# Layer norms inside eleven stages: variance from the squares of both channel tiles on TensorE, GpSimd's sums of squares given up

## The chip, the cores and the metric

The kernel runs on one NeuronCore of one Trainium2 chip. The metric is device time in microseconds (us) of one execution; several executions are timed and the median is given. TensorE (PE in the profile, its weight loads PEld), VectorE (DVE), ScalarE (ACT), GpSimd (POOL) and SyncE (SP, which issues the DMAs) each run their own queue of instructions in order and wait for each other by semaphores.

## The reference, cut to what matters

A decoder of four layers works on x of 8 sequences x 256 tokens x 256 channels in float32. Each layer has a self-attention (or something in its place), a cross-attention to a context of 77 rows, and a feed-forward part (mixtures of experts). Each of the twelve parts is called in the same way:

```
def _layernorm(x, axis=-1, eps=1e-05):
    m = jnp.mean(x, axis=axis, keepdims=True)
    v = jnp.var(x, axis=axis, keepdims=True)
    return (x - m) / jnp.sqrt(v + eps)
...
    x = x + _L0_attn_ref(_layernorm(x, axis=-1), ...)
    x = x + _L0_xattn_ref(_layernorm(x, axis=-1), ctx_1024, ...)
    x = x + _L0_ffn_ref(_layernorm(x, axis=-1), ...)
...
```

So there are twelve norms ahead of parts, over 256 channels for each of 2048 tokens, and two more on the outputs of the feed-forward parts of layers 1 and 3.

## The kernel before

x is held transposed: channels lie on the 128 partitions in KT = 2 channel tiles, the 2048 tokens along the free dimension. A norm works on NCH = 4 chunks of CH = 512 tokens. The residual and the normed x stay in SBUF for the whole kernel (`x_residual`, `x_normed`); each of the twelve stages writes its result onto the residual, and only the last store leaves the core.

The first stage and the two norms of feed-forward outputs use the function `layernorm` (lines 165 to 310), which has a block of its own. The other eleven stages (L0_xattn, L0_ffn, L1_attn, L1_xattn, L1_ffn, L2_attn, L2_xattn, L2_ffn, L3_attn, L3_xattn, L3_ffn, in this order in time) carry their norm inside their own block through the class `Norm` (lines 313 to 415). What a norm of this class issues for each chunk c is this:

- DVE (chunks 0 and 1) or POOL (chunks 2 and 3, `later_pairs`) adds the two channel tiles of x (line 334).
- PE multiplies the sum by a 128x128 matrix of 1/256 and so has the mean in every partition of PSUM bank c (`means`, line 346).
- DVE subtracts it from x (`centre`, line 398) into `x_normed`.
- ACT squares the centred chunk, both channel tiles in one instruction (`squares`, line 380).
- POOL adds the two squared channel tiles (`pair_squares`, line 390).
- PE forms the variance (`variance`, line 353): for each of 4 tiles of 128 tokens, the 128x128 tile of the summed squares is the stationary operand and one column of 1/256 is the moving one, so the variances of 128 tokens come out in one PSUM column.
- ACT takes the root (line 374), DVE the reciprocal (`scale`, line 405), PE spreads it over the partitions by four transposes (`spread_scale`, line 360), DVE multiplies (line 414).

The order on PE is written out in `scales`: with V for `variance` and S for `spread_scale`, it is V0 V1 S0 V2 S1 V3 S2 S3. V(c) waits for the centring and for POOL's sum of chunk c, S(c) for the reciprocal. ACT's order is square 0, 1, 2, root 0, square 3, root 1, 2, 3. DVE's is reciprocal 0, then for each chunk the next reciprocal ahead of the multiplication.

Ahead of V0 the cross-attention stages put some matmuls of the context (line 521) between the means and the variances. Behind S3 comes the stage's own work: in L0_ffn, L2_ffn and L3_ffn the router's product (lines 1754 and 2557), which waits for all four normed chunks; in the others a product that waits for the first chunk alone or, in the cross-attention stages, more context matmuls that wait for none.

A float32 matmul appears in the trace as two records of PEld and two of PE, a float32 transpose as one of each. A V is thus 8 pairs of records, an S 4.

Of the kernel before, what the change touches and what calls it, by code (L numbers as in the profile page):

```python
# [6 lines left out]
ALU = mybir.AluOpType  # L7
# [7 lines left out]
P = 128  # L15
B, S, D = 8, 256, 256
T = B * S
KT = D // P
# [8 lines left out]
NCH = T // CH  # L27
# [285 lines left out]
class Norm:  # L313
    CT = CH // P

    def __init__(self, st, src, dst, square=None, pairs=None):
        self.core, self.nc, self.src, self.dst = st.core, st.nc, src, dst
        self.square = st.buf("square", [P, NCH, KT, CH]) if square is None else square
        both = st.buf("channel_tiles_added", [P, 2, NCH, CH]) if pairs is None else pairs
        self.pair, self.pair_square = both[:, 0], both[:, 1]  # L320
        self.std = st.buf("std", [P, NCH, self.CT])
        self.rstd = st.buf("rstd", [P, NCH, self.CT])
        self.table = st.buf("sqrt_table", [P, 1])
        self.pair_done, self.later_pair_done = st.count("pair_done"), st.count("later_pair_done")
        self.mean_done, self.centre_done = st.count("mean_done"), st.count("centre_done")
        self.square_done, self.pair_square_done = st.count("square_done"), st.count("pair_square_done")
        self.var_done, self.std_done, self.rstd_done = st.count("var_done"), st.count("std_done"), st.count("rstd_done")
        self.spread, self.normed = st.count("spread"), st.count("normed")

# [18 lines left out]

    def variance(self, pe, c):
        pe.wait_ge(self.centre_done.sem, self.centre_done.at(c + 1))  # L350
        pe.wait_ge(self.pair_square_done.sem, self.pair_square_done.at(c + 1))
        for t in range(self.CT):
            mm = self.nc.tensor.matmul(self.core.psum[:, c, t:t + 1], self.pair_square[:, c, t * P:(t + 1) * P],
                                       self.core.mean_w[:, 0:1], start=True, stop=True)
        mm.then_inc(self.var_done.sem, 1)

    def spread_scale(self, pe, c):
# [13 lines left out]
    def squares(self, act):  # L371
# [11 lines left out]
                deviation(c - 2)  # L383
        deviation(NCH - 2)
        deviation(NCH - 1)

    def pair_squares(self, pool):
        for c in range(NCH):
            pool.wait_ge(self.square_done.sem, self.square_done.at(c + 1))
            self.nc.gpsimd.tensor_tensor(self.pair_square[:, c], self.square[:, c, 0], self.square[:, c, 1],  # L390
                                         ALU.add).then_inc(self.pair_square_done.sem, 1)

    def centre(self, dve):
        for c in range(NCH // 2):
# [23 lines left out]
def cross_attention(core, name, w, mask=None):  # L418
# [9 lines left out]
    with Stage(core, name) as st:  # L428
        norm = Norm(st, core.x, core.xn)
# [54 lines left out]
        with nc.Block() as block:  # L484
# [10 lines left out]
            @block.gpsimd  # L495
            def _(pool):
                norm.later_pairs(pool)
                nc.gpsimd.memset(v_sb[:], 0.0).then_inc(v_zeroed.sem, 1)
                norm.pair_squares(pool)
                if mask is not None:  # L500
                    nc.gpsimd.memset(kept[:], -1.0e9).then_inc(kept_set.sem, 1)
                if mask is not None:
                    for g in range(NG):
                        pool.wait_ge(topped.sem, topped.at(g + 1))
                        if g >= 2:
                            pool.wait_ge(exped.sem, exped.at(g - 1))
                        nc.gpsimd.tensor_tensor(s_sb[:, g % 2, :].rearrange("p (h s) -> p h s", s=SC),
                                                kept[:, g % 2].rearrange("p (h s) -> p h s", s=SC),
                                                top[:, g % 2].rearrange("p (h o) -> p h o", o=1).to_broadcast([P, NJ * TB * 2, SC]),
                                                ALU.subtract).then_inc(ready.sem, 1)  # L510
# [329 lines left out]
def self_attention(core, name, w):  # L840
# [8 lines left out]
    with Stage(core, name) as st:  # L849
        norm = Norm(st, core.x, core.xn)  # L850
# [48 lines left out]
        with nc.Block() as block:  # L899
# [9 lines left out]
            @block.gpsimd  # L909
            def _(pool):  # L910
                norm.later_pairs(pool)
                nc.gpsimd.memset(ones[:], 1.0).then_inc(ones_filled.sem, 1)
                nc.gpsimd.memset(v_sb[:], 0.0)
                pool.wait_ge(ones_filled.sem, ones_filled.at(1))
                nc.gpsimd.memset(ones[:, 1], 0.0).then_inc(constants.sem, 1)
                norm.pair_squares(pool)
                for u in range(NU):
                    pool.wait_ge(topped.sem, topped.at(u + 1))
                    tile = s_sb[:, u % SLOTS, 0:size(u)].rearrange("p (h s) -> p h s", h=2 * NJ)
                    nc.gpsimd.tensor_tensor(tile, tile, top[:, u % SLOTS, :].rearrange("p (h o) -> p h o", o=1)  # L920
                                            .to_broadcast([P, 2 * NJ, size(u) // (2 * NJ)]),
                                            ALU.subtract).then_inc(ready.sem, 1)
# [723 lines left out]
def linear_mixture(core, name, w):  # L1646
# [10 lines left out]
    with Stage(core, name) as st:  # L1657
        norm = Norm(st, core.x, core.xn)
# [28 lines left out]
        with nc.Block() as block:  # L1687
# [10 lines left out]
            @block.gpsimd  # L1698
            def _(pool):
                norm.later_pairs(pool)  # L1700
                norm.pair_squares(pool)
                for n in range(PAIRS * KT):
                    q, k = divmod(n, KT)
                    pool.wait_ge(w_high.sem, w_high.at(n + 1))
                    nc.gpsimd.tensor_tensor(w_lo[:, q, k], raw[:, q, k], w_hi[:, q, k].bitcast(F32),
                                            ALU.subtract).then_inc(w_low.sem, 1)
# [173 lines left out]
def spiking_mixture(core, name, w, best_first):  # L1880
# [10 lines left out]
    with Stage(core, name) as st:  # L1891
        norm = Norm(st, core.x, core.xn)
# [68 lines left out]
        with nc.Block() as block:  # L1961
# [10 lines left out]
            @block.gpsimd  # L1972
            def _(pool):
                norm.later_pairs(pool)
                norm.pair_squares(pool)

            @block.tensor
            def _(pe):
# [317 lines left out]
def routed_mixture(core, name, kind, w, route_tables, mode, select_bias=None, store=None):  # L2296
# [11 lines left out]
    with Stage(core, name) as st:  # L2308
# [23 lines left out]
        start = st.buf("first_tile", [P, E])  # L2332
# [73 lines left out]
        with nc.Block() as block:  # L2406
# [39 lines left out]
            @block.gpsimd  # L2446
            def _(pool):
                def gather(i):
                    b = i % IN_BUFS
                    if i >= IN_BUFS:  # L2450
                        pool.wait_ge(tile_turned.sem, tile_turned.at(i - IN_BUFS + 1))
                    nc.gpsimd.indirect_dma_start(rows_in[:, b, :], None, token_rows[:, :],  # L2452
                                                 bass.IndirectOffsetOnAxis(take_at[:, i:i + 1], 0)
                                                 ).then_inc(gathered[b].sem, 16)

                def scatter(i):
                    pool.wait_ge(y_moved.sem, y_moved.at(i + 1))
                    nc.gpsimd.indirect_dma_start(out_rows[:, :], bass.IndirectOffsetOnAxis(put_at[:, i:i + 1], 0),  # L2458
                                                 y_sb[:, i % 2, :], None).then_inc(scattered[i % 2].sem, 16)

                norm.later_pairs(pool)
                nc.gpsimd.memset(ones[:], 1.0).then_inc(ones_set.sem, 1)
                norm.pair_squares(pool)
                pool.wait_ge(tile_matched.sem, tile_matched.at(1))
                for q in range(4):
                    c = slice(q * 8, q * 8 + 8)
                    for v, value in ((0, copy_row), (1, weight[:])):
                        nc.gpsimd.tensor_tensor(slots_in[:, c, v, :], tile_match[:, c],
                                                value[:, c].rearrange("p (c o) -> p c o", o=1).to_broadcast([P, 8, TILES]),
                                                ALU.mult).then_inc(places_ready.sem, 1)  # L2470
                if swiglu:
                    pool.wait_ge(slotted.sem, slotted.at(1))
                    for j in range(2):
                        nc.gpsimd.memset(h[0:P // 2, j, MT - 1, :], 0.0).then_inc(h_zeroed.sem, 1)
                pool.wait_ge(tokens_out.sem, tokens_out.at(16 * CHUNKS))
                pool.wait_ge(listed.sem, listed.at(1))
                for i in range(IN_BUFS - 1):
                    gather(i)
                for i in range(TILES):
                    if i + IN_BUFS - 1 < TILES:  # L2480
                        gather(i + IN_BUFS - 1)
                    scatter(i)
# [477 lines left out]
def linear_attention(core, name, w):  # L2960
# [10 lines left out]
    with Stage(core, name) as st:  # L2971
# [56 lines left out]
        with nc.Block() as block:  # L3028
# [11 lines left out]
            def _(pool):  # L3040
                norm.later_pairs(pool)
                nc.gpsimd.memset(v[:], 1.0)
                nc.gpsimd.memset(one[:], 1.0).then_inc(ones_set.sem, 1)
                norm.pair_squares(pool)

                def shift(n):
                    pool.wait_ge(topped.sem, topped.at(n + 1))
# [287 lines left out]
def memory_filter(core, name, w):  # L3335
# [9 lines left out]
    with Stage(core, name) as st:  # L3345
# [31 lines left out]
        with nc.Block() as block:  # L3377
# [20 lines left out]
            def _(pool):  # L3398
                norm.later_pairs(pool)
                nc.gpsimd.memset(p[:, :, :, 0:PAD], 0.0).then_inc(padded.sem, 1)  # L3400
                norm.pair_squares(pool)
                pool.wait_ge(loaded.sem, loaded.at(16 * len(loads)))
                nc.gpsimd.tensor_tensor(strip_diff[:], strip_taps[:],
                                        strip_mean[:].rearrange("p (n o) -> p n o", o=1).to_broadcast([P, KT * LAGS, TAP_GROUPS]),
# [253 lines left out]
```

## Time and profile before

| what | value |
|---|---|
| median of 3 runs | 2526.31 us (2524.64 to 2528.68) |
| the profiled execution's own time | 2527.89 us |
| its span in the trace | 2526.0 us |
| PE busy | 2226.5 us, 88% of the span |
| PEld busy | 1629.1 us, 64% |
| DVE busy | 1298.3 us, 51% |
| ACT busy | 1009.4 us, 40% |
| POOL busy | 560.2 us, 22% |
| mean granted clock of TensorE | 0.922 of full speed |

Shares are of the whole span, and so averages over stages with different limits. PE's end times are modelled, so the starts of its instructions are the safer numbers. The granted clock is 1.00 where TensorE runs at 2.4 GHz and 0.50 where it runs at 1.2 GHz; in a stretch with both, the mean c says that a share of 2c - 1 of it was at 2.4 GHz.

### The profile page before, as it was taken

How to read it: one execution, taken by the hardware profiler on the slowest of the kernel's cores; microseconds unless marked ns; L12 is line 12 of the kernel's file. 1: busy time of each engine (PE TensorE's matmuls, PEld its weight loads, DVE VectorE, ACT ScalarE, POOL GpSimd, SP SyncE). 2: the span in 40 equal slices, each digit the busy share in tenths (PEclk: the TensorE clock that was granted, in tenths of full speed). 3: DMA queues.
4: the chain of work that ended last, by engine and by line, in shares of the span. 5: the costliest groups of instructions: out<-in, count | busy, mean ns of one | idle time of the engine just before them, and what ended most of it. 6: DMA issues, size and time to landing. Idle time of an engine off the chain costs nothing. (4 is left out here: it accounts for less than half of the span.)

```text
span 2526.0 us, 45572 instructions
## 1 busy us (share of the span) xinstructions
PE 2226.5 (88%) x18648; PEld 1629.1 (64%) x18648; DVE 1298.3 (51%) x1668; ACT 1009.4 (40%) x1791; POOL 560.2 (22%) x384
## 2 busy tenths in 40 slices
PE   5899988989887889978888699997899898799995
PEld 3566666667565663333465599996666665699993
DVE  3555536866684962238787422223677586311114
ACT  2566655630353544531165112111566564333331
POOL 1322311030332320011101222222344301222221
PEclk7899998989997989988998799997899998799996
DMA  6999970010000010006102566664000003455543
GB/s 214 319 327 324 334 221 18 1 35 1 26 2 20 2 51 1 1 0 137 33 2 106 184 218 220 217 220 164 3 2 2 18 1 139 149 176 182 188 150 106
DMA packets 209066, 284.85 MB, mean 113 GB/s; under 512 B 18496, under 2 KB 190160, under 8 KB 197216
## 3 DMA queue, kind: packets, MB, share of 16 engines
q1 hardware_dynamic: 201376, 261.48, 32.2%
q0 software_dynamic: 7488, 20.46, 2.4%
q8 instruction: 153, 2.51, 0.4%
q14 instruction: 49, 0.40, 0.1%
HBM read 201.56 MB, written 71.17 MB: 108 GB/s over the span
## 5 line engine op out<-in xcount | busy, mean ns | idle before, releaser
L2500 PE MATMUL psum<-L_ffn_tile_in,L_ffn_first 128*128 128x128 f32 x2964 | 346.7, 276 | 0.0
L2500 PEld LDWEIGHTS psum<-L_ffn_tile_in,L_ffn_first 128*128 128x128 f32 x2964 | 340.4, 193 | 0.1
L2546 PE MATMUL psum<-L_ffn_second,L_ffn_places 128*128 x1092 | 248.8, 379 | 1.2 <-DVE L_ffn_tile_out L2839 0.7
L2546 PEld LDWEIGHTS psum<-L_ffn_second,L_ffn_places 128*128 128x128 f32 x1092 | 201.5, 190 | 26.2 <-issue 2.0
L695 ACT COPY L_xattn_probsT<-psum 77x512 f32<-77x512 f32 x256 | 135.8, 581 | 96.2 <-PE psum L570 96.1
L2458 POOL DMA_INDIRECT L_ffn_out_rows<-L_ffn_tile_out,L_ffn_put_at x78 | 77.2, 989 | 427.9 <-ACT L_ffn_tile_out L2659 224.8
L2652 ACT ACTIVATE L_ffn_places<-psum,L_ffn_first 128x128 f32<-128x128 f32 x312 | 89.4, 370 | 191.9 <-PE psum L2500 191.9
L2839 DVE TENSOR_SCALAR L_ffn_tile_out<-psum,L_ffn_slot 128x256 f32<-128x256 f32 x39 | 18.9, 484 | 248.6 <-PE psum L2546 248.6
L570 PE MATMUL psum<-identity,L_xattn_probs 128*77 128x128 f32 x1024 | 138.4, 279 | 4.9 <-ACT L_xattn_probsT L695 4.9
L1344 POOL TENSOR_TENSOR L_attn_scores<-L_attn_scores,L_attn_max 128x1024 f32<-128x1024 f32 (+1 forms) x32 | 87.8, 2751 | 231.2 <-DVE L_attn_max L1609 231.2
L570 PEld LDWEIGHTS psum<-identity,L_xattn_probs 128*77 128x77 f32 x1024 | 115.0, 148 | 24.5 <-issue 15.8
L2814 DVE TENSOR_SCALAR L_ffn_rows_in<-L_ffn_rows_in,L_ffn_slot 128x256 f32<-128x256 f32 x39 | 13.8, 353 | 212.1 <-DMA L_ffn_rows_in<-L_ffn_token_rows,L_ffn_take_at 211.9
L920 POOL TENSOR_TENSOR L_attn_scores<-L_attn_scores,L_attn_max 128x1024 f32<-128x1024 f32 (+1 forms) x32 | 87.4, 2751 | 121.1 <-DVE L_attn_max L1135 121.1
L1605 DVE TENSOR_TENSOR L_attn_scores<-psum,L_attn_scores 128x1024 f32<-128x1024 f32 (+1 forms) x32 | 56.3, 1758 | 94.2 <-DMA L_attn_scores<-rel_scores 63.1
L753 DVE TENSOR_REDUCE L_xattn_max<-psum 128x16 f32<-128x1232 f32 x48 | 69.1, 1439 | 56.9 <-PE psum L556 56.0
L581 PE MATMUL psum<-L_xattn_probsT,L_xattn_v 77*32 77x256 f32 x1024 | 82.1, 392 | 14.4 <-DVE L_xattn_y L787 13.8
L767 DVE TENSOR_REDUCE L_xattn_sums<-L_xattn_probs 128x16 f32<-128x1232 f32 x64 | 91.2, 1428 | 4.4 <-ACT L_xattn_probs L688 4.4
L334 POOL TENSOR_TENSOR attn_channel_tiles_added<-x_residual 128x512 f32<-128x512 f32 x14 | 21.7, 1569 | 315.7 <-POOLq L1687 105.9
L688 ACT ACTIVATE L_xattn_probs<-L_xattn_scores 128x1232 f32<-128x1232 f32 x64 | 79.0, 1234 | 28.2 <-DVE L_xattn_scores L760 23.3
L2639 ACT ACTIVATE L_ffn_act_out<-psum 128x512 f32<-128x512 f32 x39 | 23.3, 598 | 164.5 <-PE psum L2500 164.5
L1567 ACT COPY _attn_probs_by_distanceT<-psum 128x512 f32<-128x512 f32 x96 | 56.3, 586 | 80.0 <-PE psum L1414 79.5
L2452 POOL DMA_INDIRECT L_ffn_rows_in<-L_ffn_token_rows,L_ffn_take_at x78 | 76.0, 974 | 34.2 <-issue 23.2
(446 smaller groups left out, 4576.7 us busy)
## 6 DMA issues: line engine op xcount, KB each, us to landing
L_ffn_first<-in_L_ffn_first SPq DMA_DIRECT2D x39, 1408.0 KB, 6.1
L_ffn_first<-in_L_ffn_first SPq DMA_DIRECT2D x39, 1028.0 KB, 4.8
rel_scores<-L_attn_by_distance SPq DMA_DIRECT2D x16, 1024.0 KB, 9.5
L_attn_scores<-rel_scores SPq DMA_DIRECT2D x16, 1024.0 KB, 7.6
rel_probs<-L_attn_probs SPq DMA_DIRECT2D x16, 1024.0 KB, 8.6
L_attn_probs_by_distance<-rel_probs SPq DMA_DIRECT2D x16, 1024.0 KB, 7.4
L_attn_lagged<-L_attn_projected SPq DMA_DIRECT2D x64, 140.0 KB, 3.2
rel_scores<-L_attn_by_distance SPq DMA_DIRECT2D x16, 512.0 KB, 8.5
```

Of the source, the lines that this page charges most:

```text
L570: mm = nc.tensor.transpose(ps[0:SC, T_BANK + a, o:o + P], src, core.ident[:])
L581: mm = nc.tensor.matmul(ps[j * ROWS:(j + 1) * ROWS, Y_BANK, blk * S:(blk + 1) * S], lhs, pT[:, quad % 2, j, :], start=(c == 0), stop=(c == ...
L688: nc.scalar.activation(p_sb[:, g % 2, :], s_sb[:, g % 2, :], ACT.Exp).then_inc(exped.sem, 1)
L695: nc.scalar.copy(pT[:, quad % 2, 2 * a:2 * a + 2, :].rearrange("p j s -> p (j s)"), ps[0:SC, T_BANK + a, :]).then_inc(turned.sem, 1)
L767: nc.vector.tensor_reduce(sums[:, blk * NJ:(blk + 1) * NJ].rearrange("p j t c -> p (j t c)"), p_sb[:, g % 2].rearrange("p (a s) -> p a s", ...
L920: nc.gpsimd.tensor_tensor(tile, tile, top[:, u % SLOTS, :].rearrange("p (h o) -> p h o", o=1) .to_broadcast([P, 2 * NJ, size(u) // (2 * NJ)]),
L1344: nc.gpsimd.tensor_tensor(tile, tile, top[:, u % SLOTS, :].rearrange("p (h o) -> p h o", o=1) .to_broadcast([P, 2 * NJ, size(u) // (2 * NJ)]),
L2452: nc.gpsimd.indirect_dma_start(rows_in[:, b, :], None, token_rows[:, :], bass.IndirectOffsetOnAxis(take_at[:, i:i + 1], 0)).then_inc(gathe ...
L2458: nc.gpsimd.indirect_dma_start(out_rows[:, :], bass.IndirectOffsetOnAxis(put_at[:, i:i + 1], 0), y_sb[:, i % 2, :], None).then_inc(scatter ...
L2500: mm = nc.tensor.matmul(ps[:, bank, o:o + P], first[:, i % W1_BUFS, src[k]:src[k] + P], xT[:, i % 2, k, :], start=(k == 0), stop=(k == KT ...
L2546: mm = nc.tensor.matmul(ps[:, Y_BANK, 0:D], h[:, i % 2, m, :], second[:, bass.ds(e * (MT * D) + m * D, D)], start=(m == 0), stop=(m == MT ...
L2652: nc.scalar.activation(h[:, i % 2, m, :], ps[:, base + m // 4, m % 4 * P:(m % 4 + 1) * P], ACT.Gelu, bias=first[:, i % W1_BUFS, bias:bias ...
```

## The change

`variance` no longer reads POOL's sum. It takes the squares of the two channel tiles as they are, one matmul each, and lets PSUM add the two products; it waits for ACT's square. `pair_squares` is gone from the class and from all seven stage functions that called it, with its semaphore. The buffer that held the sums keeps its size. `layernorm` is not touched.

```
     def variance(self, pe, c):
         pe.wait_ge(self.centre_done.sem, self.centre_done.at(c + 1))
-        pe.wait_ge(self.pair_square_done.sem, self.pair_square_done.at(c + 1))
+        pe.wait_ge(self.square_done.sem, self.square_done.at(c + 1))
         for t in range(self.CT):
-            mm = self.nc.tensor.matmul(self.core.psum[:, c, t:t + 1], self.pair_square[:, c, t * P:(t + 1) * P],
-                                       self.core.mean_w[:, 0:1], start=True, stop=True)
+            for k in range(KT):
+                mm = self.nc.tensor.matmul(self.core.psum[:, c, t:t + 1], self.square[:, c, k, t * P:(t + 1) * P],
+                                           self.core.mean_w[:, 0:1], start=(k == 0), stop=(k == KT - 1))
         mm.then_inc(self.var_done.sem, 1)
...
-    def pair_squares(self, pool):
-        for c in range(NCH):
-            pool.wait_ge(self.square_done.sem, self.square_done.at(c + 1))
-            self.nc.gpsimd.tensor_tensor(self.pair_square[:, c], self.square[:, c, 0], self.square[:, c, 1],
-                                         ALU.add).then_inc(self.pair_square_done.sem, 1)
...
                 norm.later_pairs(pool)
                 nc.gpsimd.memset(v_sb[:], 0.0).then_inc(v_zeroed.sem, 1)
-                norm.pair_squares(pool)
```

The last hunk stands in the same way in the other stage functions.

## Rows read from the trace of the kernel before

**Rows 1.** The page's busy line: us, share of the span, instructions.

```profile
PE 2226.5 (88%) x18648; PEld 1629.1 (64%) x18648; DVE 1298.3 (51%) x1668; ACT 1009.4 (40%) x1791; POOL 560.2 (22%) x384
```

**Rows 2.** Line 353 (V) by source: ns min/median/max, then idle before it and its waiters.

```profile
L353 PE MATMUL psum<-mean_weights,attn_channel_tiles_added x224: 167/250/353, 394.2 to 2001.0; 128*128 128x1 f32 x112
...
  POOL attn_channel_tiles_added L390: 2.5, 5
  POOL _ffn_channel_tiles_added L390: 0.6, 1
  POOL L_ffn_tokens L390: 0.4, 2
```

**Rows 3.** Line 390 (POOL's sums) by source, and who waited for it.

```profile
L390 POOL TENSOR_TENSOR attn_channel_tiles_added<-L_xattn_square x16: 1257/1269/1279, 390.8 to 1998.1; 128x512 f32<-128x512 f32 x16
...
  PE psum L353: 3.4, 8
```

**Rows 4.** Windows, each norm from V0's start to S3's end; PEclk third from last.

```profile
394.18:400.92 6.74, 6.67 (x50) 6.43 (x49) 3.66 (x7) 3.40 (x9) 1.78 (x2) 0.82 0.00 0
522.32:531.56 9.24, 8.67 (x49) 8.10 (x47) 5.59 (x9) 4.37 (x10) 3.77 (x3) 0.64 0.14 38
655.97:663.53 7.56, 6.45 (x50) 6.37 (x49) 5.42 (x9) 5.02 (x9) 3.73 (x3) 0.86 0.17 48
794.18:801.50 7.32, 7.24 (x50) 7.02 (x49) 3.65 (x7) 3.40 (x9) 4.40 (x3) 0.75 0.00 0
932.12:941.88 9.76, 8.98 (x50) 8.91 (x49) 5.60 (x9) 3.21 (x7) 3.77 (x3) 0.62 0.86 244
1144.28:1151.37 7.09, 6.40 (x49) 6.20 (x50) 5.12 (x9) 3.19 (x7) 6.73 (x5) 0.87 0.01 2
1251.43:1258.81 7.38, 7.17 (x49) 7.11 (x50) 3.81 (x7) 3.48 (x10) 3.58 (x3) 0.76 0.00 0
1373.82:1381.42 7.60, 7.52 (x49) 6.89 (x47) 4.88 (x8) 4.22 (x8) 3.04 (x3) 0.72 1.02 424
1761.04:1770.06 9.02, 8.57 (x50) 8.29 (x49) 5.28 (x9) 4.36 (x9) 3.57 (x3) 0.66 0.77 289
1995.81:2003.15 7.34, 7.26 (x50) 7.03 (x49) 3.66 (x7) 3.37 (x10) 2.43 (x2) 0.74 0.00 0
2129.64:2138.63 8.99, 8.57 (x49) 7.88 (x47) 5.25 (x9) 4.35 (x8) 3.53 (x3) 0.66 1.01 426
sum 88.04, PE 83.50 PEld 80.23 DVE 51.94 ACT 42.39 POOL 40.34; mean PE 7.59 PEld 7.29 DVE 4.72 ACT 3.85 POOL 3.67
```

**Rows 5.** Timeline of L0_xattn's norm, PE: start us, us, instruction.

```profile
394.18 1.84 PE L353 MATMUL psum<-mean_weights,attn_channel_tiles_added 128*128 128x1 f32 x16
395.89 0.63 PE L360 MATMUL psum<-identity,L_xattn_rstd 128*128 128x128 f32 x4
396.35 0.95 PE L353 MATMUL psum<-mean_weights,attn_channel_tiles_added 128*128 128x1 f32 x8
```

**Rows 6.** Timeline of L3_ffn's norm, from V2 on.

```profile
2132.53 1.84 PE L353 MATMUL psum<-mean_weights,L_ffn_tokens 128*128 128x1 f32 x8 [0.19 <-POOL L_ffn_tokens L390]
...
2134.23 1.09 PE L360 MATMUL psum<-identity,L_ffn_rstd 128*128 128x128 f32 x4
...
2135.11 1.71 PE L353 MATMUL psum<-mean_weights,L_ffn_tokens 128*128 128x1 f32 x8
...
2136.68 1.95 PE L360 MATMUL psum<-identity,L_ffn_rstd 128*128 128x128 f32 x8
...
2137.88 2.35 DVE L414 TENSOR_TENSOR x_normed<-x_normed,psum 128x1024 f32<-128x1024 f32 x2 [0.55 <-PE psum L360]
...
2140.38 3.64 PE L2557 MATMUL psum<-x_normed,L_ffn_wg 128*32 128x512 f32 x16 [1.75 <-DVE x_normed L414]
```

**Rows 7.** Windows behind the norms of L1_attn and L3_ffn; columns as in rows 4.

```profile
663.53:667.53 4.00, 4.00 (x9) 1.66 (x9) 2.30 (x3) 0.01 (x1) 0.00 (x0) 0.84 0.00 0
2138.63:2150.63 12.00, 8.78 (x52) 5.65 (x52) 5.52 (x15) 4.41 (x10) 0.00 (x0) 0.69 0.89 347
```

More of the change, by code:

```diff
@@ L319, in __init__ @@
         both = st.buf("channel_tiles_added", [P, 2, NCH, CH]) if pairs is None else pairs
-        self.pair, self.pair_square = both[:, 0], both[:, 1]
+        self.pair = both[:, 0]
         self.std = st.buf("std", [P, NCH, self.CT])
@@ L325, in __init__ @@
         self.mean_done, self.centre_done = st.count("mean_done"), st.count("centre_done")
-        self.square_done, self.pair_square_done = st.count("square_done"), st.count("pair_square_done")
+        self.square_done = st.count("square_done")
         self.var_done, self.std_done, self.rstd_done = st.count("var_done"), st.count("std_done"), st.count("rstd_done")
@@ L915, in _ @@
                 nc.gpsimd.memset(ones[:, 1], 0.0).then_inc(constants.sem, 1)
-                norm.pair_squares(pool)
                 for u in range(NU):
@@ L1700, in _ @@
                 norm.later_pairs(pool)
-                norm.pair_squares(pool)
                 for n in range(PAIRS * KT):
@@ L1974, in _ @@
                 norm.later_pairs(pool)
-                norm.pair_squares(pool)
             @block.tensor
@@ L2462, in _ @@
                 nc.gpsimd.memset(ones[:], 1.0).then_inc(ones_set.sem, 1)
-                norm.pair_squares(pool)
                 pool.wait_ge(tile_matched.sem, tile_matched.at(1))
@@ L3043, in _ @@
                 nc.gpsimd.memset(one[:], 1.0).then_inc(ones_set.sem, 1)
-                norm.pair_squares(pool)
                 def shift(n):
@@ L3400, in _ @@
                 nc.gpsimd.memset(p[:, :, :, 0:PAD], 0.0).then_inc(padded.sem, 1)
-                norm.pair_squares(pool)
                 pool.wait_ge(loaded.sem, loaded.at(16 * len(loads)))
```

## The prediction

> **What bounds the kernel now.** I read the busy line first, then the line views of the two operations that the change touches, then a table of the eleven norms, and last the timelines of two of them. The busy line says that PE is busy for 88% of the span and POOL for 22% [rows 1]; so the change moves work from the engine with most time to spare to the one with least. That is only an average, and what counts is who ends last inside a norm. The table of the norms answers it: from V0's start to S3's end they last 88.04 us together, PE is busy for 83.50 of them, DVE for 51.94, ACT for 42.39, POOL for 40.34 [rows 4]. PE's own queue sets the pace there; all its idle time in these stretches is 88.04 - 83.50 = 4.5 us. The line views agree: PE waited 2.5 + 0.6 + 0.4 us for POOL's sums in all eleven norms [rows 2], in 8 of 44 chunks [rows 3].
>
> The same table shows a second thing. No norm has a mean granted clock of 1.00; they lie between 0.62 and 0.87 [rows 4]. With the share 2c - 1 at 2.4 GHz, each norm's time at 2.4 GHz is 4.3, 2.6, 5.4, 3.7, 2.3, 5.2, 3.8, 3.3, 2.9, 3.5 and 2.9 us, on average 3.6 us of a mean length of 8.0; the rest runs at 1.2 GHz. What TensorE does before the fall is the same everywhere: variances, that is weight loads of 128 columns with matmuls of one column behind each.
>
> **What is removed.** 44 sums of 1269 ns on POOL [rows 3], 56 us of an engine that is not the bound. Worth to the end: at most the wait of PE for them, 3.5 us in all [rows 2], and at most the 4.5 us of all PE idle if some of it is put down to another engine. The chain of one chunk also loses POOL's 1.27 us between square and variance, but V0 starts mostly when PE gets to it. Each V now waits for ACT's square instead; behind a waiting V in PE's queue stand the next S and all the stage's matmuls. That wait ends about 1.3 us earlier than the one it replaces, so I cost it at nothing. POOL's later work (memsets, subtractions of weights, the filter's diagonals) can start sooner; it waits for data that come behind the norm, or nobody waits for it then. Nothing on SP's queue moves. The value I take for the removal is 3 us, with bounds 0 and 4.5; I count it inside the sum below, which has no idle time in it.
>
> **What is added.** Four more matmuls per variance, so 8 more pairs of records, 352 pairs in all. The trace has their exact kind, 128x1 float32 [rows 2]. Priced by starts:
> - at 2.4 GHz, V0 and V1 of L0_xattn take 395.89 - 394.18 = 1.71 us for 16 pairs [rows 5]. One V of the new kernel has these 16 pairs: 1.71 us in place of 0.855.
> - at 1.2 GHz, V2 of L3_ffn takes 2134.23 - 2132.53 = 1.70 us for 8 pairs [rows 6]: a new V takes 3.40 us.
> - an S takes 396.35 - 395.89 = 0.46 us at 2.4 GHz [rows 5] and 2135.11 - 2134.23 = 0.88 us at 1.2 GHz [rows 6]; the last pair S2 S3 takes 1.95 us at 1.2 GHz [rows 6], in which S3's wait for its reciprocal lies.
>
> Now the order V0 V1 S0 V2 S1 V3 S2 S3 with no gaps:
> - all at 2.4 GHz: 4 x 1.71 + 3 x 0.46 + 0.63 = 8.85 us (the last S by its full 0.63 us [rows 5]).
> - all at 1.2 GHz: 4 x 3.40 + 2 x 0.88 + 1.95 = 17.31 us.
> - with 3.6 to 3.9 us at 2.4 GHz as before: V0 V1 S0 take 1.71 + 1.71 + 0.46 = 3.88 us, which is just about where the clock falls now. The rest is at 1.2 GHz: V2 3.40, S1 0.88, V3 3.40, S2 S3 1.95, together 9.63. Sum 13.51 us.
>
> I take the third. The fall came after a stretch of variances each time, and the new kernel has a longer stretch of them with the S matmuls twice as thinly spread; nothing in it gives the clock cause to come back before S3. Against 88.04 / 11 = 8.00 us this is +5.5 us per norm, and 11 x 5.5 = +60.6 us. The ends are 11 x 8.85 - 88.04 = +9 us and 11 x 17.31 - 88.04 = +102 us.
>
> **Whether it reaches the end.** Behind S3 every stage goes on with PE's own queue or with DVE's last multiplication. In L3_ffn the two multiplications start 0.1 us after S2 and the router's product waits for them [rows 6], so the whole delay passes. In the cross-attention stages the context matmuls stand behind S3 in the same queue. ACT's next work stands behind root 3, which waits for V3. I take all of it as passed on. What the low clock costs behind the norm I take as unchanged: it lasted 2 x 0.16 x 4 = 1.3 us behind L1_attn's norm and 2 x 0.31 x 12 = 7.4 us behind L3_ffn's [rows 7], and the work that brought it back is the same.
>
> The trace does not show whether the second matmul onto the same PSUM column costs more than one onto a fresh column. Below, it can't cost less than nothing, which would be the removal's 4.5 us gain; above, nothing in the record's latency of 167 to 353 ns [rows 2] keeps the next one from starting every 0.107 us, so I take the measured pitch.
>
> **A rule against the trace.** The granted clock fell inside all eleven norms while PE was busy for 95% of the stretch (83.50 / 88.04) [rows 4]. The Trainium skill, TensorE: Matmul & The Clock Gate, section Why this matters for your kernels, says that throughput drops mid-kernel are avoided by leaving no idle gaps between bursts of matmuls. By that rule the new norms, denser still, would run at 2.4 GHz throughout, and the sum would be by the first line above; the trace so far disagrees. It is a rival below.
>
> **The sum.** 2527.89 + 60.6 = 2588.5 us for the profiled execution; the median of the timed runs lies 1.6 us under it, so 2587, about 2.4% slower. The likeliest case's own range is 2572 to 2602, from +4.1 to +6.9 us per norm: the clock falls earlier or later relative to V0 (2.3 to 5.4 us now).
>
> **The rivals.**
> - The clock holds, faster than before (chance 0.05). If busy time is what keeps the clock up, PE's denser queue stays at 2.4 GHz through the norm and into the work behind. Price: +9 us inside; behind, half of the low stretches comes back, between 0.6 us (L1_attn) and 3.7 us (L3_ffn) [rows 7], say 1.4 x 11 = 15 us; together -6, 2520 us. It decides the sign where the low clock behind a norm gives back over 9 / 11 = 0.8 us each. Against it: the falls at 95% busy.
> - The added loads are hidden (0.03): 8 pairs cost almost nothing because the second load overlaps the first's matmul. Then 0 to -4.5 us, 2524. Against it: 8 pairs take 0.855 us now although each moves one column, and twice that at 1.2 GHz, so loads are not hidden.
> - Half of the delay is absorbed behind the norm (0.12): something else than the norm is late there. For it: L1_ffn, L2_ffn, L3_attn and L3_ffn move 244 to 426 GB/s of loads during the norm [rows 4], and L0_ffn rounds 8 weight tiles on ACT. If these five stages give it all back, +60.6 x 6 / 11 = +33, 2559 us. Against it: the router waits for x [rows 6].
> - The clock is low from V0 on (0.08): behind the longer low stretches, or because of V0 and V1 alone, most norms run wholly at 1.2 GHz, +102 us, 2628; half of them would be +81, 2607.
> - The forecast has 0.72.
>
> **How the numbers follow.** Faster by over 0.2% (5 us, what a measurement of this kernel can tell) comes from the first rival: 0.04. Within 0.2%: the rest of it and the second, 0.03. Slower: 0.93. The range leaves out the first two rivals and the far end of the fourth, and takes in absorption: 2556 to 2610.
>
> **What would show it.** V of 1.7 us at clock 1.00 and 3.4 us at 0.50 shows the price; norm stretches of 13 to 14 us, 148 us in all, at a mean clock near 0.64, show the clock's part. The router's product should start 1.75 us behind S3, as in [rows 6]. If the norms' clock stands near 1.00, the first rival holds; if the stages behind the norms shorten by what the norms gained, the third; if the norms are over 16 us long, the fourth. A time under 2550 would make the prediction wrong.

## The result, and the profile after

The changed kernel takes 2584.68 us (median, 2581.29 to 2589.59), the kernel before 2527.49 us when timed beside it; the ratio is 1.0225, with a 95% interval of 1.0206 to 1.0243. So it is 57 us slower. The profiled execution took 2589.59 us with a span of 2587.8 us, 61.8 us more than the span before.

First the page of the changed kernel, busy time by engine and the granted clock in 40 slices:

```profile
PE 2289.6 (88%) x19000; PEld 1695.5 (66%) x19000; DVE 1300.2 (50%) x1668; ACT 1011.0 (39%) x1791; POOL 505.0 (20%) x340
...
PEclk7899998989796998997989699997899899799996
```

PE has 63 us and 352 records more than in [rows 1], POOL 55 us and 44 instructions less. DVE and ACT are as before. Next the windows of the changed kernel, each norm from V0's start to S3's end, with the columns of [rows 4]; the busy time is the first number behind the length:

```profile
395.36:409.74 14.38, 14.38 (x82) 14.37 (x81) 3.90 (x7) 3.51 (x9) 0.00 (x0) 0.60 0.00 0
529.89:542.45 12.56, 12.56 (x81) 12.14 (x79) 5.87 (x9) 5.29 (x10) 0.00 (x0) 0.69 0.25 79
671.63:685.83 14.20, 14.20 (x82) 14.18 (x81) 5.26 (x9) 4.54 (x8) 0.00 (x0) 0.61 0.02 6
...
962.42:977.21 14.79, 14.79 (x82) 14.78 (x81) 5.59 (x9) 3.24 (x7) 0.00 (x0) 0.58 0.63 161
...
1416.71:1428.68 11.97, 11.97 (x81) 11.56 (x79) 5.59 (x9) 5.03 (x9) 0.00 (x0) 0.73 1.02 423
...
2188.34:2200.50 12.16, 12.16 (x81) 11.74 (x79) 5.77 (x9) 5.24 (x9) 0.00 (x0) 0.72 1.01 427
sum 147.99, PE 147.98 PEld 146.62 DVE 54.82 ACT 45.69 POOL 3.25; mean PE 13.45 PEld 13.33 DVE 4.98 ACT 4.15 POOL 0.30
```

Read the sum line first: 147.99 us in place of 88.04, that is 60 us more in the eleven norms, and PE is busy for all but 0.01 us of it. Every idle gap of PE is gone and each norm is longer all the same. Then read the third number from the right: the mean granted clock is 0.58 to 0.73 where it was 0.62 to 0.87. Six of the eleven norms are shown; the other five lie between them. The timeline of L3_ffn's norm in the changed kernel, PE alone, answers to [rows 6]:

```profile
2188.34 3.63 PE L354 MATMUL psum<-mean_weights,L_ffn_lane_match 128*128 128x1 f32 x32
...
2191.82 0.63 PE L361 MATMUL psum<-identity,L_ffn_rstd 128*128 128x128 f32 x4
...
2192.29 2.24 PE L354 MATMUL psum<-mean_weights,L_ffn_lane_match 128*128 128x1 f32 x16
...
2194.39 1.09 PE L361 MATMUL psum<-identity,L_ffn_rstd 128*128 128x128 f32 x4
...
2195.28 3.41 PE L354 MATMUL psum<-mean_weights,L_ffn_lane_match 128*128 128x1 f32 x16
...
2198.55 1.95 PE L361 MATMUL psum<-identity,L_ffn_rstd 128*128 128x128 f32 x8
...
2202.25 2.79 PE L2547 MATMUL psum<-x_normed,L_ffn_wg 128*32 128x512 f32 x12 [1.75 <-DVE x_normed L409]
```

V0 and V1 take 2191.82 - 2188.34 = 3.48 us together, V3 takes 2198.55 - 2195.28 = 3.27 us from start to start for the 16 pairs that V0 has: the clock fell during V2. In the norms whose mean clock is 0.58 to 0.61 it fell before V1 was over. The router's product still starts 1.75 us behind S3, as it did in [rows 6]. Line 354 by source in the changed kernel shows what V waits for now, and who waits for it:

```profile
  issue: 3.7, 13
  DVE x_normed L393: 0.2, 1
who waited for it (us, times):
  ACT L_xattn_std L375: 42.9, 16
```

In the cross-attention stages ACT waits 42.9 us for V (17.2 us in the kernel before); V itself waits 0.2 us for DVE and never for POOL or ACT.

### The profile page after: what moved, and what is told of

The parts are those of the page before. It is cut to its first block and busy times, and to the rows that moved or that the text cites. A ratio compares the mean times of both kernels' runs of the same rounds, so it can differ in the third digit from the quotient of the medians.

```text
span 2587.8 us, 46234 instructions
## 1 busy us (share of the span) xinstructions
PE 2289.6 (88%) x19000; PEld 1695.5 (66%) x19000; DVE 1300.2 (50%) x1668; ACT 1011.0 (39%) x1791; POOL 505.0 (20%) x340
## 5 line engine op out<-in xcount | busy, mean ns | idle before, releaser
L1598 DVE TENSOR_TENSOR L_attn_scores<-psum,L_attn_scores 128x1024 f32<-128x1024 f32 (+1 forms) x32 | 56.3, 1758 | 96.1 <-DMA L_attn_scores<-rel_scores 57.4
L747 DVE TENSOR_REDUCE L_xattn_max<-psum 128x16 f32<-128x1232 f32 x48 | 69.1, 1439 | 57.1 <-PE psum L550 56.1
```

## The experiments

Norm stretches below are always from V0's start to S3's end, summed over the eleven norms; their rows have the columns of [rows 4]. Edits are given in short; in the expectations theory A is that of the prediction, and each names its own rivals B and C.

**The removal alone.** The changed kernel with the first tile's matmul only.

```
-            for k in range(KT):
+            for k in range(1):
```

> The removal alone: POOL's 44 sums and the wait for them are gone, and TensorE still has 8 pairs of records per variance, as in the kernel before. What is left out: the squares of the second channel tile do not enter the variance. Theory A (the time of the change is TensorE's weight loads and the low clock they bring; POOL's sums were nearly hidden): 0 to -5 us against the kernel before, so 2522 to 2527 us, norm stretches from V0 to S3 of 86 to 88 us together. Rival B (POOL's sums were worth more than PE's wait for them shows, and the change paid this back): -15 us or more. Rival C (the number that comes from where the clock falls is large and random): anything within 10 us on either side.

Measured: 2509.37 us, ratio 0.9966 [0.9952, 0.998], that is 8.6 us faster (5 to 12 by the interval), more than the 0 to 5 us of theory A, less than rival B's 15, and inside rival C's 10. Its windows, one norm in which the clock did not fall, one in which it did, and the sum:

```profile
1141.22:1147.48 6.26, 5.70 (x50) 5.38 (x49) 5.16 (x9) 3.35 (x7) 2.98 (x1) 1.00 0.01 3
...
1986.19:1993.04 6.85, 6.85 (x50) 6.83 (x49) 3.67 (x7) 3.37 (x10) 0.00 (x0) 0.76 0.00 0
sum 74.59, PE 71.11 PEld 67.50 DVE 53.22 ACT 43.83 POOL 2.98; mean PE 6.46 PEld 6.14 DVE 4.84 ACT 3.98 POOL 0.27
```

The norms are 13.4 us shorter than before. PE is idle in them for 74.59 - 71.11 = 3.5 us against 4.5, so only 1 us of this is waiting that went. The rest is clock. By the lengths and clocks of the rows, 23.1 us are at 1.2 GHz here and 48.0 us were before, and half of the difference is 12.4 us. That a shorter norm has less of itself at 1.2 GHz does not explain this: with 40.1 us at 2.4 GHz, as before, the work of these norms would take 40.1 + 2 x (51.5 + 23.1 / 2 - 40.1) = 86 us (an estimate from these rows). The clock fell later behind V0, after 4.7 us on average against 3.6, and no run here shows why. Rival C is not excluded for this part: there is one profile of each kernel, and these two executions differ by 15.9 us (2527.89 and 2512.02) where the timed runs give 8.6. What is shown is a gain of 8.6 us in the whole time.

**The addition alone.** The kernel before, POOL's sums kept, with each variance matmul issued twice.

```
         for t in range(self.CT):
-            mm = self.nc.tensor.matmul(...)
+            for again in range(2):
+                mm = self.nc.tensor.matmul(...)
```

> The addition alone: the kernel before, POOL's sums kept, with each variance matmul issued twice onto the same PSUM column, so that a variance has 16 pairs of records as in the changed kernel, of a fresh group each and not accumulated. Theory A: as the changed kernel or up to 5 us slower, since the loads are the price: +57 to +62 us, 2584 to 2590 us, norm stretches 146 to 152 us together at a mean clock of 0.6 to 0.66. Rival B (accumulating two products in one column, or reading the squares from two tiles, costs something of its own): this run is then clearly faster than the changed kernel, by 10 us or more.

Measured: 2586.16 us, ratio 1.027 [1.0241, 1.0298], 68 us over the kernel before (61 to 75 by the interval), where 57 to 62 were expected and the changed kernel has 57 (52 to 61). The sum of its windows:

```profile
sum 147.40, PE 147.37 PEld 145.97 DVE 52.99 ACT 43.60 POOL 40.70; mean PE 13.40 PEld 13.27 DVE 4.82 ACT 3.96 POOL 3.70
```

The norms take the same 147 us, with POOL's 40.70 us of sums present and hidden. So inside the norms neither the accumulation in PSUM nor the second tile costs anything of its own that shows: the price is the number of loads, and rival B falls. Whether the 11 us between 68 and 57 are POOL's sums outside these stretches stays open, since the two intervals touch.

**The changed kernel with 128 moving columns.** This keeps every load and gives TensorE columns to move behind each.

```
-                mm = self.nc.tensor.matmul(self.core.psum[:, c, t:t + 1], self.square[:, c, k, t * P:(t + 1) * P],
-                                           self.core.mean_w[:, 0:1], ...)
+                mm = self.nc.tensor.matmul(self.core.psum[:, c, t * P:t * P + 128], self.square[:, c, k, t * P:(t + 1) * P],
+                                           self.core.mean_w[:, 0:128], ...)
```

> The changed kernel with 128 moving columns in place of one in each variance matmul; the root reads column 0 of each tile. The weight loads are the same 16 pairs per variance, only the matmul behind each has 128 columns, which the spreading transposes show to cost 0.46 us for 4 pairs at 2.4 GHz, 0.115 us each against 0.107. Theory A with the clock following the columns that TensorE moves: the granted clock stays at 1.00 through the norms, a variance takes 16 x 0.115 = 1.8 us, a norm 4 x 1.84 + 3 x 0.46 + 0.63 = 9.4 us, 103 us in all, that is 45 us less than the 148 of the changed kernel, and the work behind each norm gains up to 1.5 us more: 2525 to 2545 us. Rival B (the clock follows how long TensorE is busy or idle, and the fall comes from something else in the norm): no gain, 2585 us or slower, clock still near 0.63. Rival C (the wide matmul and the load do not overlap): a variance of 3.4 us at full clock, norms of 16 us, over 2600 us.

Measured: 2525.71 us, ratio to the kernel before 1.0037 [1.0021, 1.0053]. The root reads the first column of each tile, the one change beside the matmul. First and last norm of its windows, and the sum; all eleven are alike:

```profile
387.63:397.03 9.40, 9.27 (x82) 9.02 (x81) 3.83 (x7) 2.92 (x8) 0.00 (x0) 1.00 0.00 0
...
2132.08:2141.47 9.39, 9.26 (x81) 8.78 (x79) 5.24 (x9) 3.95 (x7) 0.00 (x0) 1.00 1.01 425
sum 103.38, PE 101.95 PEld 98.54 DVE 54.13 ACT 40.40 POOL 3.32; mean PE 9.27 PEld 8.96 DVE 4.92 ACT 3.67 POOL 0.30
```

The clock is 1.00 in every norm, each norm takes 9.4 us, and 44.6 of the 147.99 us are gone although TensorE computes 128 times as much in each variance. The two ratios differ by 1.0225 - 1.0037 = 0.0188, some 47 us. Rival B (the clock follows how long TensorE is busy) falls: busy 100% of the time with one-column matmuls TensorE ran at 0.64 of full speed, busy 99% with 128 columns at 1.00.

**The kernel before with 128 moving columns.** POOL's sums kept, the same edit.

> The kernel before, POOL's sums kept, with 128 moving columns in place of one in each variance matmul; same number of weight loads. Theory A with the clock following moved columns: the clock stays at 1.00 in the norms, a norm takes 4 x 0.92 + 3 x 0.46 + 0.63 = 5.7 us of PE plus waits for POOL's sums (one sum each 1.3 us, 4 chunks), say 6.5 us against 8.0: -16 us, and the low clock behind the norms goes too, -5 to -15 us: 2495 to 2512 us, faster than both kernels. Rival B (the clock follows busy time): 0 to +5 us, as the wide matmuls bring nothing.

Measured: 2495.49 us, ratio 0.9906 [0.9885, 0.9927], faster than both kernels, by 22 us than the one before and, by the two ratios, by some 80 us than the changed one. The first norm and the sum of its windows, where the clock is again 1.00 in all eleven:

```profile
389.07:395.21 6.14, 5.93 (x50) 5.47 (x49) 3.58 (x7) 2.80 (x8) 2.19 (x2) 1.00 0.00 0
...
sum 70.82, PE 66.39 PEld 60.39 DVE 49.85 ACT 36.98 POOL 40.86; mean PE 6.04 PEld 5.49 DVE 4.53 ACT 3.36 POOL 3.71
```

Its norms are 17.2 us shorter than those of the kernel before. The low clock had been a cost of the kernel before already.

**The removal alone at a clock that does not fall.** One wide matmul per tile of tokens, no POOL's sums.

> What POOL's sums cost at a clock that does not fall: POOL's sums given up, a variance of 4 matmuls with 128 moving columns. What is left out: the squares of the second channel tile do not enter the variance. To be held against the same kernel with POOL's sums (2495.5 us, norms 70.8 us together) and against the one with 8 wide matmuls (2525.7 us, norms 103.4). Theory A (the removal is worth PE's waits for POOL, the addition is worth its loads): norms of 4 x 0.92 + 3 x 0.46 + 0.63 = 5.7 us, 63 us in all, 8 us less than with POOL's sums and 40 us less than with 8 matmuls; 2482 to 2492 us. Rival (the gain of the narrow run without POOL's sums came from where the clock fell): norms as with POOL's sums, 70 us, 2492 to 2499 us.

Measured: 2494.41 us, ratio 0.9881 [0.9864, 0.9899]. The sum of its windows:

```profile
sum 68.27, PE 64.64 PEld 59.71 DVE 51.27 ACT 40.35 POOL 2.83; mean PE 5.88 PEld 5.43 DVE 4.66 ACT 3.67 POOL 0.26
```

With the clock held, POOL's sums cost 70.82 - 68.27 = 2.6 us inside the norms, not the 8 that were expected, and the whole times are not told apart (the intervals of the two ratios overlap). Theory A's 2482 to 2492 us are missed; norms and time lie near the rival's 70 us and inside its 2492 to 2499 us. The 40 us for the four more matmuls came out as 103.38 - 68.27 = 35.1 us, 0.80 us for each V.

**Squares moving, the matrix stationary, POOL's sums kept.** POOL's sum of the squares now moves over the matrix. The root and the reciprocal work on 128x512, and the transposes fall away.

```
+        mm = self.nc.tensor.matmul(self.core.psum[:, c, :], self.core.mean_w[:], self.pair_square[:, c],
+                                   start=True, stop=True)
...
+            self.nc.vector.reciprocal(self.pair_square[:, c], self.pair_square[:, c])
```

> Another shape of the variance: the matrix of 1/256 is stationary and POOL's sum of squares moves, 512 columns, one matmul per chunk, so every partition has the variances along the tokens and the four transposes fall away; root and reciprocal then work on 128x512 in place of 128x4. PE per chunk 0.86 us at 2.4 GHz in place of 0.92 + 0.46. ACT's root about 0.6 us (copies of 128x512 take 0.58). DVE's reciprocal of 128x512 is not in the traces: bounds 0.5 us (an element per cycle as the other operations) and several us. With 0.5 to 0.6 us the norm up to its last multiplication is about 8 us, as with the wide variance: 2490 to 2500 us. With over 1 us DVE sets the pace and it is slower than that: each further us costs 44 us.

Measured: 2604.97 us, ratio 1.0323 [1.0306, 1.0341]. Two groups of the lines view of this kernel, its own reciprocal and one that the other kernels have as well:

```profile
L394 DVE RECIPROCAL attn_channel_tiles_added<-attn_channel_tiles_added 128x512 f32<-128x512 f32 x28 | 93.7, 3347 | 10.5 <-ACT attn_channel_tiles_added L363 10.5
L1131 DVE RECIPROCAL L_attn_rsums<-psum 128x256 f32<-128x256 f32 x16 | 28.1, 1758 | 11.3 <-PE psum L970 11.3
```

The reciprocal of 128x512 takes 3347 ns. That is 2.75 us over the assumed 0.6, times 44 = 121 us, and 2495 + 121 = 2616 was to be expected from it; 2605 was found. The same reciprocal stands in the trace of the kernel before too (line 1144, 1758 ns for 256 elements), and with the 178 ns for 4 elements of line 405 some 3.4 us could have been worked out from it. The low bound of this expectation was a miss of reading.

**The same without POOL's sums.** Two accumulated matmuls of 512 columns per chunk.

> The same shape without POOL's sums: both tiles of the squares move over one stationary matrix, two accumulated matmuls of 512 columns per chunk, 1.71 us at 2.4 GHz, which is as long as the changed kernel's variance, but all of it moving columns and without S behind it. Theory A with the clock following moved columns: clock 1.00 in the norms, and 10 to 20 us faster than the wide form of the changed kernel (2525.7 us) if the reciprocal is short. If the reciprocal takes over 1 us, as slow as the form with POOL's sums, since DVE and not PE ends last in both.

Measured: 2611.22 us, ratio 1.0353 [1.0328, 1.0377], near the form with POOL's sums, as expected for a long reciprocal. The 10 to 20 us of gain on PE were not reachable; that theory of PE's part isn't tested by this pair.

**The kernel before, 128 columns in all fourteen norms.** The edit of line 353 made in `layernorm` too (line 216).

> The kernel before with 128 moving columns in the variances of all fourteen norms, those of the function layernorm too (the first stage's norm and the two on feed-forward outputs). The eleven gave 22 us, 2 us each; the last norm of the kernel ran at a low clock from its start, and so do the first one's means. Theory A: 3 x (0 to 2) us more than with the eleven alone: 2490 to 2496 us.

Measured: 2494.19 us, ratio 0.9892 [0.9862, 0.9922]. It is as fast as with the eleven alone; what the three more norms bring is below what these runs tell apart.

## Why the prediction was right, and where it was not

The forecast was 2587 us (2556 to 2610) and slower; measured were 2585 us and slower. The sum and what makes it were right; the value of the removal, the price of a V at 1.2 GHz and the parts taken as unchanged were not. Step by step:

- **Who sets the pace in a norm.** PE, as read from [rows 4]. With POOL's sums gone its idle time fell from 4.5 to 0.01 us, and the doubled pairs with POOL's sums kept give the same stretches.
- **The price of a V.** The forecast went by starts: 3.40 us for 16 pairs at 1.2 GHz. By starts the changed kernel's V3 takes 3.27 us (its 3.41 us are busy time, another measure). The 3.40 came from V2 of L3_ffn, 1.70 us for 8 pairs; V3 in the same [rows 6] takes 2136.68 - 2135.11 = 1.57. So a V at 1.2 GHz was 0.13 us too dear, 0.26 us per norm in the forecast. At 2.4 GHz V0 and V1 of L3_ffn take 3.48 us, forecast 3.42.
- **The sum over the norms.** 13.51 us per norm, 11 x 13.51 = 148.6 us in all, were forecast; it is 147.99, at a mean clock of 0.64 weighted by length (0.64 forecast), which is 3.9 us per norm at 2.4 GHz (3.88 forecast). One by one they lie between 11.97 and 14.79 us. The agreement to less than 1 us is luck on top of a sound sum: most of the dear V above was made good by other terms.
- **What makes the 60 us.** The wide kernels split it. At a clock that stays at 2.4 GHz the removal gives 2.6 us and the added loads take 35.1 us. The low clock takes 147.99 - 103.38 = 44.6 us of the changed kernel's norms and 88.04 - 70.82 = 17.2 us of those before, 27.4 us more. -2.6 + 35.1 + 27.4 = 59.9 us. Nearly half of the loss is clock. The rows' own clocks agree: 105.5 us of the changed kernel's norms are at 1.2 GHz and 48.0 us of those before, and half of the difference is 28.8 us. The norms before are those of one execution. (A wide V is a little longer than a narrow one at 2.4 GHz, 1.06 to 1.13 us per 8 pairs against 0.95 to 1.02 by the busy times, so the clock's part is if anything larger.)
- **What the removal is worth.** This term was mis-sized. I took 3 us, bounded by PE's idle time of 4.5. That fits the norms at a constant clock (2.6 us), but in the kernel as it is the removal alone gave 8.6 us of the whole time. The step that failed is the upper bound, and in two places. It left out the clock: in that run's norms 12.4 of 13.4 us are clock, though why the clock fell later is open. And it left out the wait ahead of V0, which lies outside the stretches. In the changed kernel the norms show none of this gain (147.99 us, and 147.40 with POOL's sums kept); the clock has fallen in all of them by V2.

The wait ahead of V0 was there to be read in the trace of the kernel before. The first line is from the view of [rows 2], the others from the timeline of L2_attn's norm:

```profile
  DVE x_normed L398: 5.5, 7
...
1140.46 1.22 DVE L398 TENSOR_TENSOR x_normed<-x_residual,psum 128x1024 f32<-128x1024 f32 x1 [0.50 <-PE psum L346]
...
1142.86 1.27 POOL L390 TENSOR_TENSOR attn_channel_tiles_added<-L_attn_square 128x512 f32<-128x512 f32 x1 [1.19 <-ACT L_attn_square L380]
...
1144.25 0.97 PEld L353 LDWEIGHTS psum<-mean_weights,attn_channel_tiles_added 128*128 128x128 f32 x8 [0.91 <-DVE x_normed L398]
```

V0's first load starts 0.12 us behind the end of POOL's first sum (1142.86 + 1.27 = 1144.13), and DVE had centred chunk 0 by 1141.68: the wait that the view puts down to DVE was for POOL. L1_attn and L2_xattn show the same 0.12 us. In the changed kernel V's wait for DVE is 0.2 us in all. Over the eleven norms the time from the first mean to V0 is 71.1 to 74.5 us in the four profiles with POOL's sums (the kernel before, doubled, wide, wide in fourteen norms) and 66.7 to 69.1 us in the four without them (the changed kernel, the removal alone, and the wide form of each).

- **Whether it reaches the end.** It does. From S3 to the next stage's first mean, L2_ffn took 373.0 us (373.2 before), L3_ffn 387.3 to the end of the span (387.4), L1_ffn 195.7 (196.5), L3_attn 219.7 (217.9): next to nothing was given back where 244 to 426 GB/s of loads run in the norm, so the rival of absorption falls. L0_ffn took 122.6 us (118.9 before), 3.7 more. That is not the change's: in the profiles of six experiments it takes 122.4 to 123.3 us, with POOL's sums and without, so the one execution before is the short one.
- **What I took as unchanged and wasn't.** The stretch between the first mean and V0 became shorter, 68.3 us in all against 74.5; the work behind the norms longer, 1982.5 against 1978.0; and the first stage, whose code is the same, took 388.9 us against 385.5. Together +1.8 us. So terms of 3 to 6 us stood outside my sum and nearly cancelled. The first belongs at least in part to the removal, as shown above. The second is scatter as far as these profiles tell: the work behind the norms takes 1974.4 to 1983.9 us in them, in no order. In L0_ffn, the means ahead of V0 show that the clock makes such terms too:

The timeline of the kernel before, PE, the last six records of the means ahead of V0 in L0_ffn:

```profile
517.94 4.54 PE L346 MATMUL psum<-_ffn_channel_tiles_added,mean_weights 128*128 128x512 f32 x6 [0.55 <-DVE _ffn_channel_tiles_added L334]
```

and the same six in the changed kernel:

```profile
527.21 2.84 PE L346 MATMUL psum<-_ffn_channel_tiles_added,mean_weights 128*128 128x512 f32 x6 [0.55 <-DVE _ffn_channel_tiles_added L334]
```

They took 1.7 us less with nothing changed in them; their weight loads start 0.86 us apart in the trace before, where the granted clock is 0.50 until 521.3, and 0.43 us apart in the one after, where it is 1.00. The first stage, where the kernel leaves it unchanged, lies between 377.7 and 388.9 us in the profiles here, so its 3.4 us are within scatter.

- **The chances.** By the list of rivals 0.04 falls within 0.2% and 0.92 is slower, not 0.03 and 0.93.
- **The rule that spoke against it.** In the changed kernel TensorE was busy for 147.98 of 147.99 us and its clock stood at 0.58 to 0.73; with the same loads and 128 moving columns it stood at 1.00. The Trainium skill, TensorE: Matmul & The Clock Gate, section Why this matters for your kernels, has it that leaving no idle gaps avoids the drop. The traces here say that gaps filled with weight loads and one-column matmuls do not avoid it. The rival built on this rule (2520 us) falls, with its own sign; the clock that it hoped for was had by the wide form.

## What to carry to other kernels

A matmul with one moving column cost here nearly as much as one with 128 (1.71 against 1.79 us for 16 pairs at 2.4 GHz, by starts), the load of its stationary tile, so giving up an addition on an idle engine for twice as many such matmuls moves work to where it is dearest; count loads, not products. In the stretches of loads with one column moving behind each the clock fell in all eleven norms of both kernels, and what runs at 1.2 GHz takes twice as long: look at the granted clock of such stretches before pricing anything in them. If the moving side is free behind the load, as it was here, widening it costs nearly nothing and can keep the clock (22 us, 0.9%, for an edit of the matmul and of the root that reads its result); the root and reciprocal still read one column, since a reciprocal of the full width costs 3.3 us.

## What the runs showed of the hardware that I had not expected

- Wide moving operands behind float32 weight loads are almost free: by busy times, V of 8 pairs takes 0.95 to 1.02 us with 1 column and 1.06 to 1.13 us with 128, at 2.4 GHz, while 128 columns held the clock at 1.00 in all eleven norms of all four kernels that had it, 1 column in none of the eleven of the changed kernel.
- Where the clock falls in such a stretch weighs more than the waits in it: the removal alone took 1 us of idle time out of the norms and had 23.1 us at 1.2 GHz in place of 48.0, for a reason that these runs do not show.
- A wait for two semaphores was put down to the engine that had long been done: V0's load in L2_attn waited 0.91 us for POOL's sum and the view names DVE.
- DVE's reciprocal is slow per element: 178 ns for 128x4, 1758 ns for 128x256, 3347 ns for 128x512 in float32, while a multiplication of 128x1024 takes 1220 ns.
